# Graph stage: outputs turned one pair later, transposes of the exponentials behind the last pair, the product of values and weights behind the next slot's statistics

**Profiler page.** The page is one execution under the profiler, slowest core; times in us unless marked ns, Lnnn a source line. Parts: engine busy times, 40 slices in busy tenths (PEclk is TensorE's granted clock), DMA queues, the critical chain, the costliest instruction groups (busy, mean ns, idle before and its releaser), DMA issues.

```text
span 1939.5 us, 30372 instructions
## 1 busy us (share of the span) xinstructions
PE 1805.1 (93%) x9744; PEld 1122.9 (58%) x9744; DVE 1440.1 (74%) x2877; ACT 1040.4 (54%) x2392; POOL 539.8 (28%) x474
## 2 busy tenths in 40 slices
PE   4999999999999999778999999999999999999996
PEld 3555555555555555435666666666666666666664
DVE  2888899998999999755767766676667666767652
ACT  4455555554455555326665666566656655665551
POOL 0000111111111011015543654365346534653000
PEclk9999999999999999998999999999999999999997
DMA  3433533334454343413133134323422331332011
GB/s 91 141 131 131 188 132 135 137 137 153 137 207 137 137 153 116 153 58 120 55 130 130 50 106 138 104 76 103 141 81 83 119 139 65 102 119 82 24 38 60
DMA packets 103152, 220.23 MB, mean 114 GB/s; under 512 B 10114, under 2 KB 72084, under 8 KB 102996
## 3 DMA queue, kind: packets, MB, share of 16 engines
q1 hardware_dynamic: 93396, 205.31, 30.8%
q10 hardware_dynamic: 9600, 12.99, 1.9%
HBM read 154.32 MB, written 63.95 MB: 113 GB/s over the span
## 4 chain that ended last, share of the span: by engine, by line
PE 35%; issue 7%; ACT 6%; DVE 5%; DMA 2%; ACTq 1%; DVEq 0%; POOL 0%; SPq 0%
PE a_ps_f L1540 12%; PE a_ps_p L1593 7%; PE a_ps_o L1606 6%; PE a_ps_s L1582 6%; PE a_ps_m L1540 3%; ACT a_prob L1486 2%; DVE a_raw L325 2%; ACT a_h L307 2%; DMA a_rdn_all<-rdn_rows_scratch 1%; DVE a_prob L1672 1%; DMA rdn_rows_scratch<-a_rdnT 1%; ACTq L1462 1%; ACT a_guest L294 1%; ACT a_s_hi L1450 1%; DVE a_res L1710 0%
## 5 line engine op out<-in xcount | busy, mean ns | idle before, releaser
L1174 DVE SCALAR_TENSOR_TENSOR g_prob<-g_g_all,g_qb,g_adjT 128x512 f32<-128x512 f32 x768 | 546.1, 781 | 74.8 <-PE g_ps_o L1042 74.5
L1042 PE MATMUL g_ps_o<-g_prob,g_h 128*33 128x512 f32 x1536 | 356.5, 600 | 9.2 <-DVE g_prob L1174 9.2
L1486 ACT ACTIVATE a_prob<-a_prob,a_neg_max 128x512 f32<-128x512 f32 x384 | 273.5, 714 | 126.7 <-DVE a_neg_max L1672 126.7
L1672 DVE CUSTOM_DVE_ANT_0 a_prob<-a_ps_s,a_mask 128x512 f32<-128x512 f32 x384 | 249.1, 686 | 80.1 <-PE a_ps_s L1582 79.3
L1593 PE MATMUL a_ps_p<-a_ident,a_prob 128*128 128x128 f32 x1536 | 211.4, 281 | 16.8 <-ACT a_prob L1486 16.8
L1593 PEld LDWEIGHTS a_ps_p<-a_ident,a_prob 128*128 128x128 f32 x1536 | 165.8, 142 | 90.6 <-issue 60.5
L1659 DVE SCALAR_TENSOR_TENSOR a_s_lo<-a_ps_f,a_b_cols,a_s_hi 128x512 fp32r<-128x512 f32 x92 | 69.1, 751 | 193.2 <-ACT a_s_hi L1450 157.8
L1606 PE MATMUL a_ps_o<-a_probT,a_v 128*64 128x512 f32 x768 | 208.8, 622 | 2.4 <-DVE a_context L1697 2.4
L1042 PEld LDWEIGHTS g_ps_o<-g_prob,g_h 128*33 128x33 f32 x1536 | 84.0, 111 | 213.2 <-issue 175.4
L725 POOL TENSOR_TENSOR g_rstd<-g_mv,a_minus_half 128x4 f32<-128x4 f32 x16 | 23.4, 1464 | 638.6 <-DVE g_mv L1094 623.8
L1492 ACT ACTIVATE a_probT<-a_ps_p 128x512 f32<-128x512 f32 x192 | 114.1, 594 | 140.4 <-PE a_ps_p L1593 140.1
(11 more groups left out here) (156 smaller groups left out, 3744.9 us busy)
## 6 DMA issues: line engine op xcount, KB each, us to landing
g_g_all<-g_rows_scratch SPq DMA_DIRECT2D x96, 512.0 KB, 5.7
raw_scratch<-g_raw SPq DMA_DIRECT2D x16, 794.0 KB, 4.9
a_raw<-raw_scratch SPq DMA_DIRECT2D x16, 794.0 KB, 7.2
g_xin<-x SPq DMA_DIRECT2D x16, 768.0 KB, 7.2
h_scratch<-g_h SPq DMA_DIRECT2D x16, 768.0 KB, 3.3
gate_scratch<-g_gate SPq DMA_DIRECT2D x16, 768.0 KB, 7.4
a_gate<-gate_scratch SPq DMA_DIRECT2D x16, 768.0 KB, 8.9
a_h<-h_scratch SPq DMA_DIRECT2D x16, 768.0 KB, 9.5
```

Source lines behind the costliest of these rows:

```text
L1042: pe.matmul(ps_o[pr % 2][64 * a:64 * a + GE + 1, :], h2[att.parity][:, m, h], prob[:, n % 8], start=m == 0, stop=m == NT - 1).then_inc(pro ...
L1174: dve.scalar_tensor_tensor(out=prob[:, n % 8], in0=g_all[:, g_slot(b, pr) + a], scalar=qb[p][:, m, h:h + 1], in1=adjT[p][:, m], op0=ALU.ma ...
L1486: act.activation(tile, tile, ACT.Exp, bias=neg_max[:, h, t:t + 1], scale=-1.0, accum_out=den[:, h, t:t + 1]).then_inc(exp_done.sem, 1)
L1672: dve.tensor_tensor_reduce(out=prob[:, prob_slot(b, g, t, a)], in0=ps_s[a][:, :], in1=mask[b.parity][:, t], scale=-1.0 / AE ** 0.5, scalar ...
```

**Old kernel.**

| quantity | value |
|---|---|
| time, median of 3 | 1937.37 us (1935.91 to 1942.39) |
| the profiled execution's own time | 1941.65 us |
| its span in the profile | 1939.5 us |
| mean granted TensorE clock | 0.987 of full |
| TensorE (PE) busy | 1805.1 us, 93% |
| VectorE (DVE) busy | 1440.1 us, 74% |
| ScalarE (ACT) busy | 1040.4 us, 54% |
| GpSimd (POOL) busy | 539.8 us, 28% |

**Task.**

```python
h = jnp.maximum(_layernorm(x), 0.0)
v = jnp.einsum('bnd,ade->bane', h, W)                  # values, 12 heads of 32
th = jnp.tanh(v)
attn = th @ w_src + swapaxes(th @ w_dst)               # 512 x 512 for each head
attn = jnp.where(attn >= 0, attn, 0.2 * attn)          # leaky
attn = softmax(jnp.where(adj, attn, -999.0))
feat_out = elu(attn @ v + b)
gate = sigmoid(h @ H_w.T + H_b)
x = x + gate * feat_out + (1.0 - gate) * h
```

**Change tried.** TensorE turns pair `pr - 1` behind the product of pair `pr`, before the front's work of that pair; the last pair is turned in the next slot, between the gates and the mean. The transposes of the exponentials' rows (`front_qbT`) and their copy (`front_qb`) move from pair 4 to pair 5. ScalarE makes the gates before it copies the tail's last turned pair. VectorE's product of values and weights (`front_h2`) moves from the end of a slot to the beginning of the next one, behind the statistics of the batch after, and `finish` moves from pair 0 to pair 1.

```diff
 # ScalarE
             front_after = [[(front_transposed,)], [(front_h, 0, 1), (front_cast,), (front_h, 2)],
-                           [(front_thT,), (front_adjT,)], [], [(front_qb,)], []]
+                           [(front_thT,), (front_adjT,)], [], [], [(front_qb,)]]
...
                 for pr in range(PAIRS):
+                    if att is not None and pr == 0:
+                        gates(att)
                     if tail is not None and pr == 0:
                         turned(tail, PAIRS - 1)
                     if att is not None and pr == 0:
-                        gates(att)
                         mean(att)
...
 # TensorE
             front_before = [[(front_transpose,)], [(front_h, 0, 1)], [(front_thT,)], [(front_rows,)],
-                            [(front_qbT,)], []]
+                            [], [(front_qbT,)]]
...
                 if att is not None:
                     gates(att)
+                if tail is not None:
+                    turn(tail, PAIRS - 1)
+                if att is not None:
                     mean(att)
...
+                    if att is not None and pr > 0:
+                        turn(att, pr - 1)
                     if f is not None:
-                        for step, *args in front_before[pr]:
-                            step(f, *args)
-                    if att is not None:
-                        turn(att, pr)
-                    if f is not None:
-                        for step, *args in front_after[pr]:
+                        for step, *args in front_before[pr] + front_after[pr]:
                             step(f, *args)
...
 # VectorE
             front = [[[front_norm], [], [front_shift], []], [[], [], [front_transposed], []], [[], [], [], []],
-                     [[], [], [], [front_colsum]], [[], [], [front_rows], []], [[], [], [], [front_h2]]]
+                     [[], [], [], [front_colsum]], [[], [], [front_rows], []], [[], [], [], []]]
...
+                        if (pr, part) == (0, 0) and att is not None:
+                            front_h2(att)
                         if part < 2 and att is not None:
                             probabilities(att, pr, part)
-                        if part == 2 and pr == 0 and tail is not None:
+                        if part == 2 and pr == 1 and tail is not None:
                             finish(tail)
```

**Forecast.** TensorE was taken to set the graph stage's pace, about 49 us a slot; of 2.5 us of waits, later adjacency transposes and VectorE's products left 0.75 us, about 11 us over 15 slots: 1926 us, range 1911 to 1938.

**Outcome.** New time over old: 0.9964, so close to no change.

The changed kernel takes 1930.38 us (median of 6 runs, 1926.6 to 1934.4) against 1936.97 us for the kernel before in the same session (6 runs): a ratio of 0.9964, 95% interval 0.9947 to 0.9982, so 6.6 us faster. The profiled execution took 1934.4 us, its span is 1932.3 us.

A forecast was written before the change was run, and what follows sets the result against it.

The forecast's parts named there:

- both waits of TensorE nearly all go: Graph-stage slot: TensorE's waits for ScalarE's output copy and the exponentials' rows should nearly all go, about 2.5 us a slot.
- pair 5 can't end before VectorE's products: VectorE's eight products end near 637.8, so pair 5 not before about 638.2: 1.2 us earlier instead of 2.5.
- the adjacency transposes come about 1 us later: Fourth adjacency transpose, and so pair 3, about 1 us later; 0.55 us covered, pair 3 starts about 0.45 us late.
- the product of values and weights is done under the gates and the mean: VectorE's product, now behind the next statistics, should still be done under the 8.7 us of gate and mean matmuls.
- each of fifteen slots gives 0.75 us, 11 us in all,: Graph stage: after both losses about 0.75 us a slot is left as gain, over 15 slots about 11 us.

**Why the prediction was right in direction and range, and where its sum was wrong.**

The forecast was 1926 us, about 11 us less than before, in a range of 1911 to 1938; measured were 6.6 us less (1930.38 against 1936.97, ratio 0.9964, interval 0.9947 to 0.9982). The main cause is the later turning of the outputs: with the turns moved (and ScalarE's gates and `finish` with them) but the exponentials and the product of values and weights left in place, the kernel took 1927.55 us (0.9932); with only these two moved, 1955.49 us (1.0093). A slot below is the pass over one batch, and pair 5 its last pair of heads.

*That both waits of TensorE nearly all go* was right by the list of waits: the copy ahead of a turn and the exponentials' rows no longer stand in it. Their size, 2.5 us a slot, was read too high: the stretch from 100 to 900 us takes in the last slot's six waits of 0.69 us. An undisturbed slot had 1.24, 0.25 and 0.72 us, 2.2 in all. And moving the exponentials was no gain: with them back behind pair 4 TensorE waits 0.99 us for them again, and the slot is shorter, 48.57 us against 48.77. That wait was time in which pair 5 had to wait for its products in any case.

*That pair 5 can't end before VectorE's products* was right, and it is why the 2.2 us of waits gave only 0.48 (49.25 to 48.77). The step that failed is a size: the forecast let pair 5 end 0.4 us behind the last product (637.8 to 638.2), and it ended 1.10 us behind it (636.48 to 637.58). So, counted from pair 0, pair 5 ended 0.56 us earlier than before, not 1.2. Part of this was made good by luck: from pair 5's end to the next pair 0, where the last turns and the exponentials' transposes now stand, took 0.09 us more than before (9.93 against 9.84), where 0.5 was forecast. Of the moved work it is the exponentials' transposes that cost: with them behind pair 5, it ends 0.23 us earlier (38.85 us after pair 0 against 39.08), but the gates start 0.44 us later behind it (0.78 against 0.34): some 0.20 us lost a slot.

*That the adjacency transposes come about 1 us later* was right in kind and a little too large: pair 2 to pair 3 grew by 0.71 us, and pair 3 came 0.20 us late against pair 0 (22.97 against 22.77), where 0.45 was forecast. With ScalarE's copy of the turned pair behind the adjacency 0.34 us of the 0.71 came back, in full, as a shorter slot.

*That the product of values and weights is done under the gates and the mean* was right: pair 0 still starts 9.15 us after the gates in the slots behind the first, the long ones too. With this product moved and the exponentials not, the fifteen slots took 733.2 us; with neither moved, 733.6.

*That each of fifteen slots gives 0.75 us, 11 us in all,* was wrong by the first fifteen slots, which gave 2.4 us together (741.2 to 738.8). Eight gave about 0.5 us or, in the first, 1.2; the other seven are 49.14 to 50.30 us long. There VectorE's products for pair 0 begin later against the gates (3.5 us after them instead of 0.8 in one such slot), take up to 8.4 us beside GpSimd's work, and the shift of the next batch's normalisation stands behind them. Most of that lateness comes with the turns, since with them alone these products begin 2.5 us after the gates and five slots are long; the rest goes with the exponentials, for whose copy the product of values and weights now waits. With the shift placed after four of pair 0's eight products 2.8 us came back.

*What the forecast left out* is the last slot: 71.1 us before and 66.9 after, 4.2 us, the largest single gain. Without a next batch to fill in, TensorE, ScalarE and VectorE wait there for each other in turn: TensorE's product of a pair, the turn, the first projections of the next layer, ScalarE's and VectorE's work on these, VectorE's next products, the next pair. The 0.69 us that TensorE waited for the copy ahead of each turn lay in that circle, and a pair now starts every 10.58 us instead of 11.33. With the turns alone that slot took 67.4 us; with only the exponentials and the product of values and weights moved, 71.4. So the total came out near the forecast by luck: a gain that was not in its sum stands in place of one that was.

**What to carry to other kernels.**

A wait that vanishes from the list may have been covered by another that was not yet seen; ask what the next operation would have waited for. Work that is moved behind the real limit (here the exponentials' transposes, behind VectorE's eight products for the last pair) is added to the time; ahead of it their wait had cost nothing. Two moves that remove neighbouring waits are to be timed apart: here one brought more alone than with the other, by the sums of the first fifteen slots. And count the first and last rounds of a pipeline by themselves, since a latency that costs little among other work is paid in full where nothing fills it.

**What the runs showed of the hardware.**

With the exponentials and the product of values and weights moved and the turns left in place, TensorE stood for 2.11 us in one slot, worked for about 0.9 us (from 648.27), and then the granted clock fell from 1.00 to 0.50 of full, which is 1.2 GHz, for some three microseconds (0.50 from 649.2 to 652.5, 1.00 again from 652.7); pair 5 took 5.33 us instead of 3.63. That happened in ten of fifteen slots, and in others with the same schedule ahead of it did not. In the first fifteen slots of the kernel before, the waits of 1.24 us and less in a piece brought no such fall; in its last slot, with waits of 2.3 to 2.4 us, the clock fell twice. The Trainium skill, "TensorE: Matmul & The Clock Gate", section "What's actually happening", states that the array's clock has just two levels, 1.2 and 2.4 GHz, by how busy TensorE has been; the trace agrees, with 0.50 and 1.00.

VectorE's products of 128x512 took 0.67 us each alone (5.36 us for eight). In one of the long slots after the change they took 8.39 us for eight, 1.05 us on average: five of the eight took 1.27 us each while GpSimd did elementwise work, the other three 0.66, and DMA's share was 0.00 in that stretch. The Trainium skill, "GPSIMD Engine Reference", section "1. Specifications", states that GpSimd shares its SBUF interfaces with VectorE and that VectorE's instructions with two SBUF inputs contend there; these products read `g_all` and `adjT`, both in SBUF, and the trace agrees.

A wait inside a group of matmuls counts as busy in the profile: the share of TensorE rose from 93% to 95% in a kernel that does the same work.
